# A graph kernel: edge scoring dealt one step sooner, and pick products written to two places in turn

## What was changed

`spread_work` prices a group at 2.9 and a pick at 1.0 (2.6 and 1.35 before), gives a step a room of 30, from step 24 on 35 (31 before), and lets a part's work begin in the step of its end (`s >=` instead of `s >`). The groups and picks dealt to each step, worked out from the code (s for scores, p for picks; parts in order):

| step | 8 | 9 | 10 | 11 | 12 | 13 | 14 | 15 | 16 | 17 | 18 |
|---|---|---|---|---|---|---|---|---|---|---|---|
| before | - | 11s | 11s | 11s | 3s 17p | 22p | 17p | - | 11s | 11s | 11s 1p |
| after | 10s | 10s | 10s | 6s 12p | 30p | 14p | - | 10s | 10s | 10s | 3s 21p |

| step | 19 | 20 | 21 | 22 | 23 | 24 | 25 | 26 | 27 | end |
|---|---|---|---|---|---|---|---|---|---|---|
| before | 22p | 22p | 4p 9s | 11s | 6s 11p | 22p | 2p 10s | 11s | 1s 21p | 7p 22s 28p |
| after | 28p | 10s | 10s | 6s 12p | 23p | 12s | 10s 6p | 22p | - | 22s 28p |

A pick's two products go to `picked[0]` and `picked[1]`, and each waits for one product fewer.

```diff
-        picked = part(spare, S0, [KH], F16)
+        picked = [part(spare, S0, [KH], F16), part(work, 17536, [KH], F16)]
...
             left = [(k, kind, cost, n) for k in range(PARTS)
-                    for kind, cost, n in (("score", 2.6, PART_TILES[k] // RG), ("pick", 1.35, (PART_COLS[k][1] - PART_COLS[k][0]) // 2))]
+                    for kind, cost, n in (("score", 2.9, PART_TILES[k] // RG), ("pick", 1.0, (PART_COLS[k][1] - PART_COLS[k][0]) // 2))]
             at = 0
             for s in range(GE + 1):
-                room = 31.0
-                while left and s > PART_STEPS[left[0][0] + 1] or left and s == GE:
+                room = 30.0 if s < PART_STEPS[-2] else 35.0
+                while left and s >= PART_STEPS[left[0][0] + 1] or left and s == GE:
...
                 for c in range(2):
                     t = 2 * i_column(k, i) + c
-                    after(dve, pick["done"], 2 * i + c)
-                    stt(out=picked[:, 0:n], in0=tile_no[:, 0:n], scalar=tile_of[:, t:t + 1], in1=bank(5 + i % 2 * 2)[:, c * KH:c * KH + n],
+                    after(dve, pick["done"], 2 * i + c - 1)
+                    stt(out=picked[c][:, 0:n], in0=tile_no[:, 0:n], scalar=tile_of[:, t:t + 1], in1=bank(5 + i % 2 * 2)[:, c * KH:c * KH + n],
                         op0=ALU.is_equal, op1=ALU.mult, accum_out=att[:, t:t + 1]).then_inc(pick["done"], 1)
```

## The computation

```python
h = relu(layernorm(x));  x = x + gcn2(h)              # two graph convolutions over the edges
h = relu(layernorm(x))
h_proj = einsum('nd,rde->rne', h, relation_weight)    # one 64x64 matrix for each relation
t_r, h_r = h_proj[etype, src], h_proj[etype, dst]
att = sum(t_r * tanh(h_r + efeat), axis=-1)           # the score of an edge
a = segment_softmax(att, dst)
h_nb = segment_sum(h[src] * a[:, None], dst)
out = leaky_relu((h + h_nb) @ res_w1.T) + leaky_relu(h * h_nb @ res_w2.T)
return x + out
```

## Baseline

| | |
|---|---|
| median of 3 runs | 3904.87 us (3899.4 to 3909.29) |
| profiled execution, its own time | 3897.68 us |
| its span in the trace | 3896.0 us |
| POOL busy | 2846.5 us (73%) |
| DVE busy | 2547.9 us (65%) |
| PE busy | 1908.0 us (49%) |
| ACT busy | 1863.8 us (48%) |
| L1349, the scatters of rows to slots, x392 | 386.3 us busy, 156.2 us idle before |
| L1353, the gathers of neighbours (h), x392 | 417.0 us busy, 111.6 us idle before |

### Its profile

One profiled execution on the slowest core, in us unless ns is written; L12 is line 12 of the kernel. 1 busy time (PEld: TensorE's weight loads), 2 busy tenths in 40 slices (PEclk: granted clock), 3 DMA queues, 4 the chain that ended last, 5 costly groups with the idle time before them and its releaser, 6 DMA issues.

```text
span 3896.0 us, 42532 instructions
## 1 busy us (share of the span) xinstructions
PE 1908.0 (49%) x10767; PEld 1495.1 (38%) x10767; DVE 2547.9 (65%) x5158; ACT 1863.8 (48%) x5179; POOL 2846.5 (73%) x4049
## 2 busy tenths in 40 slices
PE   5719997565556412222200003553555665766563
PEld 2206665454444312212200002433444544665553
DVE  9957774778787489999934233694787556444442
ACT  0008885567676557777601002212212224877773
POOL 8888884888888487888667777777777401878787
PEclk9969998556565555555555556766756785666665
DMA  6577775445454346666532224524444421212120
GB/s 236 223 265 241 268 262 184 128 153 164 153 168 147 125 156 208 214 210 205 162 77 73 80 68 135 149 67 139 134 120 131 136 82 37 70 55 63 53 63 21
DMA packets 261701, 548.06 MB, mean 141 GB/s; under 512 B 107792, under 2 KB 119930, under 8 KB 261462
## 3 DMA queue, kind: packets, MB, share of 16 engines
q1 hardware_dynamic: 179702, 445.68, 34.4%
q0 software_dynamic: 81760, 99.65, 10.3%
HBM read 275.18 MB, written 273.83 MB: 141 GB/s over the span
## 4 chain that ended last, share of the span: by engine, by line
POOL 38%; issue 14%; DVE 12%; PE 9%; ACT 6%; DMA 5%; POOLq 0%; SPq 0%; DVEq 0%; ACTq 0%
POOL arena L1353 20%; POOL result L1344 9%; DMA work<-slot_rows 4%; POOL slot_rows L1349 4%; POOL work L1353 3%; PE banks L1952 2%; POOL pause L1361 2%; DVE spare L950 1%; PE banks L1938 1%; PE banks L1981 1%; DVE spare L941 1%; ACT work L1535 1%; PE banks L2032 1%; ACT work L1524 1%; ACT work L1758 1%
## 5 line engine op out<-in xcount | busy, mean ns | idle before, releaser
L1344 POOL DMA_INDIRECT result<-work,outi x392 | 474.6, 1211 | 315.2 <-DVE work L1052 194.4
L1353 POOL DMA_INDIRECT work<-in_x,dsafe x392 | 438.6, 1119 | 112.7 <-POOL pause L1361 104.9
L1353 POOL DMA_INDIRECT arena<-g_by_node_and_edge,m_idx x392 | 433.4, 1106 | 116.2 <-POOL pause L1361 108.2
L1349 POOL DMA_INDIRECT slot_rows<-work,dsafe x392 | 386.3, 986 | 156.2 <-POOL pause L1366 66.1
L1353 POOL DMA_INDIRECT arena<-h_by_node_and_edge,m_idx x392 | 417.0, 1064 | 111.6 <-POOL pause L1361 60.0
L1843 PE MATMUL banks<-ident,work 128*128 128x128 f32 x392 | 96.6, 395 | 589.6 <-ACT arena L1506 543.4
L1353 POOL DMA_INDIRECT arena<-input_and_place_by_node,src_i x252 | 311.0, 1234 | 75.0 <-POOL pause L1361 73.0
L1843 PEld LDWEIGHTS banks<-ident,work 128*128 128x128 f32 x392 | 67.1, 208 | 610.9 <-issue 557.8
L1535 ACT ACTIVATE work<-work,q_stat 128x64 f32<-128x64 f32 x784 | 264.7, 428 | 0.9 <-DVE q_stat L624 0.9
L1524 ACT ACTIVATE work<-work,q_stat 128x64 f32<-128x64 f32 x784 | 260.3, 339 | 0.0
L1952 PE MATMUL banks<-work 128*128 x1112 | 201.3, 339 | 99.1 <-ACT work L1690 86.9
(11 more groups left out here) (339 smaller groups left out, 6778.7 us busy)
## 6 DMA issues: line engine op xcount, KB each, us to landing
slot_rows<-work SPq DMA_DIRECT2D x64, 834.0 KB, 8.2
work<-slot_rows SPq DMA_DIRECT2D x139, 384.0 KB
input_and_place_by_node<-arena SPq DMA_DIRECT2D x49, 528.0 KB, 3.1
g_by_node_and_edge<-arena SPq DMA_DIRECT2D x49, 512.0 KB, 5.4
arena<-x_of_destination SPq DMA_DIRECT2D x56, 448.0 KB, 4.2
work<-g_by_node_and_edge SPq DMA_DIRECT2D x49, 512.0 KB, 3.7
h_by_node_and_edge<-work SPq DMA_DIRECT2D x49, 512.0 KB, 2.7
work<-h_by_node_and_edge SPq DMA_DIRECT2D x56, 448.0 KB, 3.8
```

The source lines that it names most:

```text
L1344: pool.indirect_dma_start(out=table[:, :], out_offset=bass.IndirectOffsetOnAxis(ap=idx, axis=0), in_=of, in_offset=None, bounds_check=boun ...
L1349: pool.indirect_dma_start(out=table[:, :], out_offset=bass.IndirectOffsetOnAxis(ap=idx, axis=0), in_=of, in_offset=None).then_inc(signal, 16)
L1353: pool.indirect_dma_start(out=to, out_offset=None, in_=table[:, :], in_offset=bass.IndirectOffsetOnAxis(ap=idx, axis=0)).then_inc(signal, 16)
```

## Timing with the edit

Run time stayed within half a per cent, down by 0.38%.

| | before | after |
|---|---|---|
| median | 3901.19 us (15 runs) | 3886.03 us (15 runs) |
| lowest to highest | 3894.57 to 3909.75 us | 3875.14 to 3900.41 us |
| ratio, 95% interval | | 0.9962 (0.9951 to 0.9974) |
| profiled execution, own time and span | 3897.68, 3896.0 us | 3887.96, 3886.2 us |
| first full step to last pick (2317.0 and 2321.3 us on) | 928.0 us | 915.0 us |

The change makes the kernel 15 us faster, 10 to 19 by the interval. The forecast was 3866 us, 39 us less than the 3904.87 of the kernel before, so the direction is right and the size is not; 3886 us lies just inside the stated range of 3838 to 3890. The last row is read from the traces: from the end of the scan that opens step 8 to the end of the last pick. The trace of after reaches that scan 4.3 us later, by nothing that the change touches, so the stage itself lost 13 us.

A forecast was written before the change was run, and what follows sets the result against it. DVE's list of scores and picks was taken as the edge-scoring stage's bound from about 2666 us on. Terms 27 + 7 + 10 - 5 = 39 us less gave 3866 us, 8 in 10 between 3838 and 3890.

The forecast's parts named there:

- The two places: In the picks of the edge-scoring stage: the second product's wait costs 0.11 us a pick, some 140 on the chain; counted 10 us.
- The early start: At 2666 us, where step 16's rows land: ten groups and two more done instead of three; 27 us leave the chain.
- DVE stays the laggard and keeps the gain: Behind 2666 us in the edge-scoring stage: DVE remains the laggard, so the 27 us gained there are kept.
- The stall at the end: After step 26's 22 picks: step 27 has no work, last rows land about when DVE is done; some 5 us lost.
- POOL released early: Before 2666 us in the edge-scoring stage: POOL no longer held gives perhaps 7 us.
- The way to slower: Steps 9 and 16: sooner work holds ACT's copies and POOL's scatters some 15 us, giving 3920 us; chance of slower 0.06.

## Review

### Why the prediction was right in direction and wrong in size

**The two places, forecast 10 us: right, if anything too small.** A pick's second product no longer waits for the first: 0.34 us between them became 0.23 (0.30 for the product itself, overlapped), and picks go at 0.99 us instead of 1.05 to 1.15. With this edit alone the kernel took 0.9942 of the time before (15 to 31 us less), by the traces 9.8 us less inside the stage. It is by itself enough for the whole measured gain.

**The early start, forecast 27 us: there, and then given back.** At 2756.1 us in both traces the kernel after had made 30 groups of part 1, the one before 22, some 28 us ahead. But with the new deal alone, without the two places, the kernel took 1.0006 of the time before (0.9987 to 1.0025). The step that failed is the sentence that DVE stays the laggard and keeps the gain: it counted groups and picks, and left out the third kind of work on DVE's list, the sort of the next part, which is spread between them, and the holes that the new prices add.

**The main cause: the sort now stands beside picks, 16 to 19 us.** In the kernel after, 21 picks of step 18 go at 1.82 us and 12 of step 22 at 2.44 us, where picks alone go at 1.02: 34 us. Before, 22 picks of step 20 went at 1.43, 4 of step 21 at 2.78 and one of step 18 at 4.18, against 1.19 and 1.1 alone: 15 us. That is 19 us more. Counted over all 140 picks from step 18 on it is 16: they took 173.7 us in the kernel before, 160.7 us with the two places alone, and 177.0 us in the kernel after. The groups gave nothing back for it: 3.07 us each before, 3.08 after. That the place makes the price was measured by itself: some 26 us of added operations cost 24.9 us beside picks and 7.6 us beside groups.

Taking the sort away from the picks recovers a part only. Moving it to the 3 and 6 groups of the same steps brought nothing (0.9959 against 0.9962), because so few groups can't hide it. A deal with groups alone in the sort's steps took 0.9937, 10 us less than the change (the intervals just overlap), since its groups went at 3.29 us each; it is no faster, beyond noise, than the two places without any early start (0.9942).

**The second cause: the new prices and rooms, taken for harmless.** By themselves they took 1.0035 of the time before (1.0017 to 1.0054). The start one step sooner by itself took 0.9963 (0.9948 to 0.9978), and with the new prices and rooms 1.0006: they cost some 17 us on top of it. Ten groups to a step make a fourth step with groups out of part 1's 33. By the traces, from step 18 on, six steps of the kernel after begin with groups, 5.4 us behind the scan, where four did, and the holes between groups, picks and scans are 12.0 us more than before, 5.5 of them the stall at the end. How much of the 17 us is these holes and how much the sort, no run tells apart.

**The stall at the end, forecast 5 us: right.** The last part's first group stood 7.7 us behind the last pick, 2.2 us before: 5.5 us, for the rows of step 27 were sent until 3132.9 us and the picks ended at 3134.0. Its 22 groups then took 2.93 us each, not 2.79, 3 us more: in the kernel before they ran at the full clock nearly throughout, in the kernel after at first they did not. The windows of the kernel before, then of the kernel after (us; busy us of PE, PEld, DVE, ACT, POOL with counts; granted clock of TensorE; DMA share, GB/s):

```profile
3160.00:3170.00 10.00, 5.79 (x39) 4.29 (x38) 4.26 (x11) 3.31 (x7) 0.00 (x0) 0.99 0.50 144
3170.00:3180.00 10.00, 6.30 (x43) 4.80 (x44) 3.93 (x10) 3.53 (x8) 0.00 (x0) 1.00 0.47 133
```

```profile
3160.00:3170.00 10.00, 8.05 (x43) 7.43 (x42) 3.51 (x9) 2.82 (x6) 0.00 (x0) 0.71 0.33 89
3170.00:3180.00 10.00, 6.58 (x36) 5.74 (x36) 3.51 (x9) 2.91 (x6) 0.00 (x0) 0.83 0.48 148
```

**POOL released early, forecast 7 us: nothing.** POOL had been held 10.7 us in three waits up to 3040 us, but 7.3 of it for the rows of step 24, far behind the point where I put it. The send of step 15 started at 2605.4 before and at 2610.4 after, in a stage that began 4.3 us later. The way to slower that the prediction named, scatters held in steps 9 and 16, did not come either: POOL's first wait for ACT's copies in this stage stands at 2815 us, in step 20.

**The sum.** Forecast 27 + 7 + 10 - 5 = 39. By the traces 28 (the early start, with the cheaper picks of part 0 in it) + 0 (POOL) + 13 (cheaper picks from step 18 on) - 16 (the sort beside picks) - 12 (the holes, 5.5 at the end and 6.5 elsewhere) = 13, which is what the stage lost; the medians say 15. Of the errors of the sum the 16 us for the sort are the largest, the 7 us for POOL and the 6.5 us of holes come next. Each trace is of one execution, so a single term can be off by some us.

### What to carry to other kernels

Count every kind of work on the lagging engine before moving some of it: here filler work cost by its neighbours, about a third of itself beside groups that leave the engine gaps (7.6 of 26 us), nearly all of itself beside picks that keep it busy (24.9 of 26). A schedule dealt by two prices is blind to this, and to what it costs to begin a step with the other kind of work. And look for what releases the first piece of a stage: here the load of a later step's features, which waits for rows to be sent, stood in the same queue ahead of slot loads whose rows had landed, DVE stood still for 27.87 us in the kernel after until it was through, and setting it behind them brought the kernel before 35 us (0.9909 of its time), more than the whole change, and the change 21 us.

### What the runs showed of the hardware that was not expected

The last 22 groups cost 61.3 us (2.79 each) in the kernel before and 71.0 us (3.23 each) in the kernel with the start sooner alone, without any other work beside them. The chains show where the time goes: in the latter (shown first) four transposes take 1.11 us and the products 1.77, where the kernel before (shown second) has 0.66 and 1.17.

```profile
3133.99 3.20 DMA work<-slot_rows
3137.24 1.11 PE banks L1938 x4
3138.35 1.77 PE banks L1952 x8
3140.21 0.43 DVE dinv_e L904
3140.66 3.29 DMA work<-slot_rows
```

```profile
3158.13 3.17 DMA work<-slot_rows
3161.35 0.66 PE banks L1938 x4
3162.11 1.17 PE banks L1952 x8
3163.37 0.43 DVE dinv_e L904
3163.82 3.36 DMA work<-slot_rows
```

The granted clock over stretches of 10 us there was 0.67 to 0.81 and 0.84 to 1.00 of full speed, a mix of the levels of 1.2 and 2.4 GHz, after picks at 0.50 (1.2 GHz) in both. The same 22 groups took 61.3 to 71.1 us over the traces of all these kernels, so single traces can differ by 10 us there, and the verdicts above go by repeated times.
